# Side work of a dense attention paced by TensorE time, products in column strips, and smaller steps in the experts' router

**Profile.** How to read it: one execution, slowest core, us unless ns; L and a number is a source line. 1 busy time by engine, 2 the same in 40 slices (tenths; PEclk the granted TensorE clock), 3 DMA queues, 4 the chain that set the end, 5 groups by cost and what they waited for, 6 DMA issues and landing times. The chain is left out here.

```text
span 14832.5 us, 275382 instructions
## 1 busy us (share of the span) xinstructions
PE 12839.3 (87%) x107154; PEld 4394.1 (30%) x107154; DVE 6102.4 (41%) x15052; ACT 11367.3 (77%) x14143; POOL 1447.6 (10%) x1173
## 2 busy tenths in 40 slices
PE   5689989989998999899898989988777799997888
PEld 3432323323232322223232323222111333333222
DVE  5554444434343433434333434431100544444665
ACT  0078898898988898888988888899998576763333
POOL 1110000000000000000000000000000000002333
PEclk7699999999999999999999999999999798988999
DMA  0000000000000000000000000000000000002222
GB/s 17 14 7 9 8 11 7 7 12 8 8 7 10 8 9 10 10 7 8 12 8 8 6 10 11 7 9 5 4 1 7 9 16 17 12 12 49 60 53 51
DMA packets 550583, 201.51 MB, mean 14 GB/s; under 512 B 515111, under 2 KB 524434, under 8 KB 549266
## 3 DMA queue, kind: packets, MB, share of 16 engines
q1 hardware_dynamic: 549266, 183.28, 5.8%
HBM read 123.59 MB, written 59.85 MB: 12 GB/s over the span
## 5 line engine op out<-in xcount | busy, mean ns | idle before, releaser
L1278 ACT ACTIVATE probs<-ring 128x898 f32<-128x898 f32 (+1 forms) x11200 | 9326.9, 942 | 1035.7 <-PE ring L1229 1012.1
L1213 PE MATMUL acc<-probs,v 128*5 128x449 f32 x44800 | 5350.6, 546 | 755.0 <-ACT probs L1278 678.8
L1229 PE MATMUL ring<-qt,kt 32*128 32x449 bf16 (+1 forms) x22400 | 2258.1, 362 | 155.9 <-ACT probs L1278 147.3
L1229 PEld LDWEIGHTS ring<-qt,kt 32*128 32x128 bf16 (+1 forms) x22400 | 636.0, 91 | 4547.0 <-ACT probs L1278 3734.0
L1908 ACT ACTIVATE ca_probs<-ca_ring 128x1024 f32<-128x1024 f32 (+4 forms) x1744 | 1268.0, 781 | 594.6 <-PE ca_ring L1853 407.8
L1213 PEld LDWEIGHTS acc<-probs,v 128*5 128x5 f32 x44800 | 709.7, 85 | 2173.7 <-issue 2107.6
L2309 ACT ACTIVATE moe_gate<-moe_ps_a 128x512 f32<-128x512 f32 (+1 forms) x672 | 369.0, 551 | 847.1 <-PE moe_ps_b L2270 843.8
L613 POOL TENSOR_TENSOR arena<-arena,hm 128x392 f32<-128x392 f32 x512 | 438.5, 887 | 4355.1 <-DVE arena L708 4313.4
L2269 PE MATMUL moe_ps_a<-moe_f,moe_w_all 64*64 64x512 f32 (+3 forms) x1792 | 694.8, 605 | 187.8 <-DVE moe_hid L2206 163.6
L1853 PE MATMUL ca_ring<-ca_qkt 128*128 128x512 bf16 (+4 forms) x3488 | 769.1, 337 | 16.0 <-ACT ca_probs L1908 14.4
L1875 PE MATMUL ca_acc<-ca_probs,ca_v 128*17 128x512 f32 (+4 forms) x6976 | 741.8, 501 | 29.9 <-issue 29.3
(11 more groups left out here) (346 smaller groups left out, 12142.9 us busy)
## 6 DMA issues: line engine op xcount, KB each, us to landing
moe_spread<-shares SPq DMA_DIRECT2D x48, 1024.0 KB
ca_x<-seq SPq DMA_DIRECT2D x16, 800.0 KB, 5.5
w_x<-tokens SPq DMA_DIRECT2D x512, 12.2 KB
tokens<-arena SPq DMA_DIRECT2D x512, 12.2 KB
w_x<-padded SPq DMA_DIRECT2D x512, 12.2 KB
padded<-arena SPq DMA_DIRECT2D x512, 12.2 KB
x<-seq SPq DMA_DIRECT2D x8, 800.0 KB, 5.5
moe_x<-x SPq DMA_DIRECT2D x8, 800.0 KB, 9.7
```

The source lines that it names most:

```text
L1213: ins = mm.matmul(acc[32 * h:32 * h + D + 1, 0:WIDTHS[qb]], v[b % 2][0:keys_of(t), t, 4 * hg + h, :], probs[0:keys_of(t), h % 2, 0:WIDTHS[ ...
L1229: ins = mm.matmul(ring[0:keys_of(t), n % RING, h % 2, 0:WIDTHS[qb]], kt[s % 2][rows, t * P:t * P + keys_of(t)], qt[s % 2][rows, qb * WIDE: ...
L1278: sc.activation(pb[n % PROBS][0:keys_of(t), :, 0:width], ring[0:keys_of(t), n % RING, :, 0:width], ACT.Exp).then_inc(exp_done, 1)
```

**Starting point.**

| | before |
|---|---|
| median of 3 | 14836.94 us (14825.19 to 14849.95) |
| the profiled execution | 14834.8 us, span 14832.5 us |
| TensorE busy | 12839.3 us, 87% |
| ScalarE busy | 11367.3 us, 77% |
| VectorE busy | 6102.4 us, 41% |
| GpSimd busy | 1447.6 us, 10% |

**Reference program.**

```python
h = tokens(x)                  # 8 images, patches to 56x56 tokens of 64 channels; two Swin blocks:
                               #   x = x + proj(softmax(q k^T + bias [+ mask]) v);  x = x + w2 gelu(w1 norm(x))
h = concat([cls_tok, h], 1)    # 3137 tokens
h = h + attn(layernorm(h))     # 16 heads of 4, dense softmax over 3137 keys
h = h + ffn(layernorm(h))      # causal attention (4 heads of 16), then 8 experts, the best 2 of each token:
                               #   out += weights[:, e] * ((silu(f @ w1[e].T) * (f @ w3[e].T)) @ w2[e].T)
```

**Change tried.** The product with v puts v2 in the weights and writes the four head pairs of a pair of windows to four column strips of 32, already transposed; a 0/1 mask ("own") keeps each window's half when VectorE evicts. So the probabilities are divided by their sums before they are turned (w_norm), the separate turn of the output (w_ot) goes, and the bias of the projection is added to the residual in w_square. The product with v is one unit instead of two, w_v two instead of one. The down product of the perceptron writes its two halves of the sum to two column strips, which m_back adds through a stacked identity. Slots are dealt by a table of TensorE times instead of their number, at most one with a product per step, and the sums of a block come at step 3 instead of 1. In the experts the router's picks are ten slots instead of three, with the same operations, and the product on GpSimd is made for one expert at a time.

```diff
+COST = {"p_mm": 0.84, "w_xt": 0.55, "w_qk": 1.01, "w_v": 0.6, "w_sc": 0.86, "w_pt": 0.59, "w_pv": 1.0, "w_pr": 1.07,
+        "m_xt": 0.53, "m_up": 0.95, "m_down": 0.86, "m_back": 0.6, "xt": 0.56, "qkv": 0.82, "turn": 0.4, "ot": 0.53, "proj": 0.56}
+QUIET = 0.4
+SUMS_AT = 3
+def cost(slot):
+    return sum(COST[e[0]] for e in slot if e[0] in COST) or QUIET
...
-        slots.append([("w_v", n)] + [("w_square", n + 1)] * more)
-        slots += [[("w_sc", n, 0)], [("w_sc", n, 1)], [("w_sc", n, 2), ("w_exp", n, 0)], [("w_sc", n, 3)],
-                  [("w_pt", n, 0), ("w_exp", n, 1)], [("w_pt", n, 1)] + [("w_scale", n + 1)] * more, [("w_pv", n, 0)],
-                  [("w_pt", n, 2)], [("w_pt", n, 3)], [("w_pv", n, 1)]]
+        slots += [[("w_sc", n, 0)], [("w_sc", n, 1)] + [("w_square", n + 1)] * more, [("w_sc", n, 2), ("w_exp", n, 0)], [("w_sc", n, 3)],
+                  [("w_v", n, 0), ("w_exp", n, 1), ("w_norm", n, 0)], [("w_v", n, 1), ("w_norm", n, 1)], [("w_pt", n, 0), ("w_norm", n, 2)],
+                  [("w_pt", n, 1), ("w_norm", n, 3)], [("w_pt", n, 2)] + [("w_scale", n + 1)] * more, [("w_pt", n, 3)], [("w_pv", n)]]
...
-        at, of, taken = 0, BLOCKS * (TILES - 2), 0
+        whole, spent = sum(map(cost, mixed)), 0.0
+        at, of, taken = 0, BLOCKS * (TILES - 2) + (s == 0), 0
...
-                if t == 1 and (s or qb):
+                if t == SUMS_AT and (s or qb):
                     events.append(("sums", s * BLOCKS + qb - 1))
-                if t >= 2:
+                elif t >= 1:
                     at += 1
-                    while taken < at * total // of:
+                    busy = False
+                    while taken < total and (at == of or spent + cost(mixed[taken]) / 2 <= whole * at / of):
+                        banked = any(e[0] in COST for e in mixed[taken])
+                        if banked and busy and at < of:
+                            break
+                        busy = busy or banked
                         events += mixed[taken]
+                        spent += cost(mixed[taken])
                         taken += 1
...
+                def w_norm(n, p):
+                    at = pr[:, p, :, 0:NW]
+                    dve.wait_ge(w_exp_ready, START + 2 * n + p // 2 + 1)
+                    steps.link(vec.reduce_sum(den[:, p, :], at, AX.X))
+                    steps.link(vec.reciprocal(den[:, p, :], den[:, p, :]))
+                    vec.tensor_tensor(at, at, bcast(den[:, p, :], NW), ALU.mult).then_inc(w_norm_ready, 1)
...
-                            ins = mm.matmul(bank(u)[:, col:col + 2 * VW], pt[p][:, h, :], v2[:, 2 * p:2 * p + 2, h, :], start=True, stop=True)
+                            ins = mm.matmul(bank(u)[32 * h:32 * h + 32, p * P:(p + 1) * P], v2[:, p, h, :, :].rearrange("p w d -> p (w d)"), pt[p][:, h, :],
+                                            start=True, stop=True)
...
-                        ins = mm.matmul(bank(u)[0:C, 0:GROUP * TP], w2[m % 2][:, k, :], hid[g][:, k, :], start=(k == 0), stop=(k == HK - 1))
+                        ins = mm.matmul(bank(u)[C * k:C * k + C, 0:GROUP * TP], w2[m % 2][:, k, :], hid[g][:, k, :], start=True, stop=True)
...
-    return slots + [[("most", b)], [], [("pick", b, 0)], [("pick", b, 1)], [("pick", b, 2)], [("wt", b)], [("base", b)], []]
+    return slots + [[("most", b)], []] + [[("pick", b, i)] for i in range(PICKS)] + [[("wt", b)], [("base", b)], []]
...
-                    pw.tensor_tensor(fe[nb % 2][C:P, :, 0:width], spread_[nb % 2][C:P, :, 0:width], whole, ALU.mult).then_inc(fe_ready, 1)
+                    for e in range(E):
+                        pw.tensor_tensor(fe[nb % 2][C:P, e, 0:width], spread_[nb % 2][C:P, e, 0:width], f[b % 2][C:P, q * QW:q * QW + width],
+                                         ALU.mult).then_inc(fe_ready, 1)
...
-                    if k == 0:
-                        pe.wait_ge(fe_ready, START + nb + 1)
+                    if k % 3 < 2:
+                        pe.wait_ge(fe_ready, START + E * nb + (k * P + P - 1) * E // HIDDEN + 1)
```

More of the change, by code:

```diff
@@ L147 @@
 HP = SH // 2
-VW = 2 * SD + 2
+VW = 2 * SD
 TP, GROUP = 112, 4
@@ L152 @@
 FILL_BANKS = 2 * RING
-BANKED = ("p_mm", "w_xt", "w_qk", "w_v", "w_sc", "w_pt", "w_pv", "w_ot", "w_pr", "m_xt", "m_up", "m_down", "m_back", "sums", "xt",
+BANKED = ("p_mm", "w_xt", "w_qk", "w_v", "w_sc", "w_pt", "w_pv", "w_pr", "m_xt", "m_up", "m_down", "m_back", "sums", "xt",
           "qkv", "turn", "ot", "proj")
@@ L262, in front_shares @@
         span = [s for s in range(HG * (b - 1) - 1, HG * (b - 1) + HG - 1) if s >= 0]
-        own = [len(beside_slots(s)) for s in span]
-        level = (len(slots) + sum(own)) / len(span)
+        own = [sum(map(cost, beside_slots(s))) for s in span]
+        level = (sum(map(cost, slots)) + sum(own)) / len(span)
         at = 0
         for n, s in enumerate(span):
-            to = len(slots) if n == len(span) - 1 else at + max(round(level - own[n]), 0)
+            to, room = at, level - own[n]
+            while to < len(slots) and (n == len(span) - 1 or room > cost(slots[to]) / 2):
+                room -= cost(slots[to])
+                to += 1
             shares[s] = slots[at:to]
@@ L332, in tower @@
         w_col = both("w_col", [C, 2])
-        wq, wk, wv, wo = (both(n, [P, C]) for n in ("wq", "wk", "wv", "wo"))
+        wq, wk, wv, wo, bo = (both(n, [P, C]) for n in ("wq", "wk", "wv", "wo", "bo"))
+        own = sb("own", [P, P])
         hm = sb("hm", [P, SH])
@@ L349, in tower @@
         k_sb = piece[3].rearrange("p (w t) -> p w t", t=SLOT)
-        on, *w_y = (t.rearrange("p (w c) -> p w c", c=C) for t in piece[4:7])
+        w_y = [t.rearrange("p (w c) -> p w c", c=C) for t in piece[4:6]]
         hid = [arena[:, g * HK * GROUP * TP:(g + 1) * HK * GROUP * TP].rearrange("p (k t) -> p k t", k=HK) for g in range(GROUPS_M)]
         mtab = piece[0].rearrange("p (a b n) -> p a b n", a=2, b=2)
-        v2 = sb("v2", [P, 8, HP, VW])
+        v2 = sb("v2", [P, PAIRS, HP, 2, VW])
         mx = sb("mx", [P, PAIRS, SH])
         pr = sb("pr", [P, PAIRS, SH, SLOT])
-        rden = sb("rden", [P, 8, 2])
+        den = sb("den", [P, PAIRS, SH])
         w_ot = sb("w_ot", [P, PAIRS, P])
@@ L360, in tower @@
         w1, w2 = both("w1", [P, HK, P]), both("w2", [P, HK, C])
-        b2 = both("b2", [C, 1])
-        m_yt = [w_xs4[0:C, 2 * u:2 * u + 2, :, :].rearrange("c a w t -> c (a w t)")[:, 0:GROUP * TP] for u in range(2)]
+        b2 = both("b2", [P, 1])
+        fold = sb("fold", [P, C])
+        m_yt = [w_xs4[:, 2 * u:2 * u + 2, :, :].rearrange("c a w t -> c (a w t)")[:, 0:GROUP * TP] for u in range(2)]
         m_xs = both("m_xs", [TP, GROUP, C])
@@ L418, in tower @@
         tok_view = lambda b: tokens.rearrange("(b n p) c -> b p n c", b=B, p=TP)[b]
-        padded_fills = [(w[C:P, :], 0.0) for pair in (wq, wk, wv, wo) for w in pair] + [(w[C:P, :, :], 0.0) for w in w1]
+        padded_fills = [(w[C:P, :], 0.0) for pair in (wq, wk, wv) for w in pair] + [(w[C:P, :, :], 0.0) for w in w1] + [(w[C:P, :], 0.0) for w in b2]
         fills = (padded_fills + [(half[:, :], -0.5), (ht[C:K, :], 1.0), (ot[C:K, :], 1.0), (kt[0][:, :], 0.0)]
@@ L422, in tower @@
                  + [(t[:, :, :, :], 0.0) for t in slots] + [(slots[1][:, :, :, 24:27], 1.0), (acc_sb[:, :], 0.0)]
-                 + [(t[:, :, :], 0.0) for t in w_x] + [(pr[:, :, :, :], 0.0), (w_ht[C:P, :, :], 0.0), (w_ot[C:P, :, :], 0.0),
-                    (qs[:, :, :, :], 0.0), (w_ht[C:K, :, :], 1.0), (w_ot[C:K, :, :], 1.0), (v2[:, :, :, :], 0.0),
-                    (v2[0:SLOT, :, :, 2 * SD:2 * SD + 1], 1.0), (v2[SLOT:P, :, :, 2 * SD + 1:VW], 1.0),
+                 + [(t[:, :, :], 0.0) for t in w_x] + [(pr[:, :, :, :], 0.0), (w_ht[C:P, :, :], 0.0),
+                    (qs[:, :, :, :], 0.0), (w_ht[C:K, :, :], 1.0), (v2[:, :, :, :, :], 0.0),
                     (m_ht[C:P, :], 0.0), (m_ht[C:K, :], 1.0)])
@@ L436, in tower @@
             tables += [(w_col[i][:, :], a[f"norm1_{i}"]), (wq[i][0:K, :], a[f"wq_{i}"]), (wk[i][0:K, :], a[f"wk_{i}"]),
-                       (wv[i][0:K, :], a[f"wv_{i}"]), (wo[i][0:K, :], a[f"wproj_{i}"]), (m_col[i][:, :], a[f"norm2_{i}"]),
+                       (wv[i][0:K, :], a[f"wv_{i}"]), (bo[i][:, :], a[f"bproj_{i}"]), (m_col[i][:, :], a[f"norm2_{i}"]),
                        (w1[i][0:K, :, :], a[f"w1_{i}"].rearrange("k (h p) -> k h p", p=P)), (w2[i][:, :, :], a[f"w2_{i}"]),
-                       (b2[i][:, :], a[f"b2_{i}"].rearrange("o c -> c o"))]
+                       (b2[i][0:C, :], a[f"b2_{i}"].rearrange("o c -> c o")), (fold[C * i:C * i + C, :], a["ident"][0:C, 0:C])]
+            tables += [(wo[i][r * VW:(r + 1) * VW, :], a[f"wproj_{i}"][r // 2 * VW:(r // 2 + 1) * VW, :]) for r in range(P // VW)]
+        tables.append((own[:, :], a["own"]))
         CONSTS = 16 * len(tables)
@@ L688, in w_square @@
                 def w_square(n):
+                    layer = place(n)[1]
```

(76 more changed lines are left out.)

23 lines of the change are left out of this document (10 added, 13 removed).

**Predicted.** TensorE and ScalarE were taken to share the dense stage's load, neither full. Some 525 us of TensorE time there, about 90 us from short router bursts and some 7 us from the product in parts gave 14,230 us, range 13,950 to 14,560.

**Outcome.** Faster: a run takes 5.1% less time than it did.

The changed kernel takes 14077.37 us (median of 4, 14071.32 to 14083.8) against 14840.49 us of the kernel before beside it: ratio 0.9487, 95% interval 0.9474 to 0.9501. The profiled executions differ by 756.7 us (14832.5 and 14075.8 us of span).

| stage | before | after | difference |
|---|---|---|---|
| front of the first image | 804.7 | 802.6 | -2.1 |
| dense stage | 10625.1 | 10062.7 | -562.4 |
| causal attention | 2058.7 | 2064.4 | +5.7 |
| experts | 1344.0 | 1146.1 | -197.9 |

What follows compares the result with a forecast made beforehand.

Steps and rivals of the forecast that it cites:

- What bounds the dense stage: Units beside dense attention: TensorE and ScalarE share the load, neither full; with TensorE time removed, ScalarE would be busy 95%.
- The floor of ScalarE's work: Dense attention with units beside it: ScalarE's own 1787 us per 2000 us stretch, a floor 850 us lower over 4725 steps.
- 525 us of TensorE time: Dense attention with units: 115 us saved per 2000 us stretch, 525 us in all if TensorE's idle share stays.
- The product with v in strips: Window units beside dense attention: four column strips cut TensorE time per row of windows from 3.95 to 0.55 us.
- The down product: Perceptron units beside dense attention: 1.72 us a group on TensorE halves in two strips, saving 0.86 us.
- The turn of the output: Window units beside dense attention: this separate TensorE step goes, saving 0.63 us per row of windows.
- the spacing: Dense attention: spacing units by cost, with later sums, should allow ScalarE 95% busy and could give more; no separate size.
- the router's long bursts: Experts: they make TensorE wait 163.6 us for VectorE's gated product; short ones should save about 90 us.
- the product in eight parts: Experts: splitting this product saves some 7 us, once.
- The front: Nearly serial front of the first image: gains on TensorE, loses on VectorE, about nothing in all.
- The rival: Dense steps: normalising before the turn holds the side bank near 1.3 us, 438 times; 570 us lost, 14,950 us; slower 0.08.

**Why the prediction was right, and where its steps were not.**

The time forecast was 14,230 us and 14077.37 us were measured: the direction was right and the gain larger than said. Its mechanism held in the dense stage, though with wrong sizes; its mechanism for the experts did not.

- **What bounds the dense stage.** The forecast: both engines share the load, TensorE is to be relieved, and ScalarE would then be busy 95%. Measured: 1900.2 of 2000 us, 95.0%. The main cause of the whole result is this: ScalarE waited 1012.1 us for scores in the kernel before and 440.4 us after, and the dense stage fell from 10625.1 to 10062.7 us, which is 562 of the 757 us. That ScalarE came out at 95% is luck in part: the forecast got there with a saving of TensorE time that was not made, and with the strips alone ScalarE is busy 1846.6 of 2000 us, 92%. The floor of ScalarE's work, said to lie 850 us lower, lies (2000 - 1786.6) x 4.57 = 975 us lower; 850 us is what TensorE's idle time gives.
- **How much TensorE time goes.** The forecast summed 525 us of TensorE time and took it as the gain; at an unchanged idle share, which it assumed, that would have been 525 / 0.907 = 579 us (TensorE was busy 90.7% of the stretch). The busy time of these products fell by 383 us. Three prices were off. The product with v in strips was put at 0.55 us a row of windows and takes 121.7 / 112 = 1.09 us: a multiplication in fp32 stands in the trace as two instructions (the 16 of a row as 32, as the rows of the old product already showed), and the sum multiplied the price of one instruction by 16. The table of costs in the changed kernel itself has 1.0 us for this product. The down product was to halve from 1.72 us a group and takes 98.3 / 98 = 1.00 us. And the adding of its two halves, left out of the sum, went from 42.4 to 97.9 us in all. The turn of the output was priced right: 70.4 / 112 = 0.63 us.
- **What the dealing gives.** The forecast said the spacing "should allow" the gain and "could give more", without a number. With the strips alone, units dealt by number, the dense stage gains 309 us; with the dealing alone 12 us, no more than the spread between executions; with both 562 us. So 253 us hang on the two together. Of these, 106 us are the sums at step 3: put back to step 1, TensorE again waits 118.3 us for VectorE's copy of the accumulator. The other 147 us are the even dealing. The dealing alone failed in part because the old units were too long for it: with the product with v cut from units of 2.0 us to units of 1.0, and w_v in two, it gains 125 us instead of 12 (some 90 us between the two by the medians), with the same products on TensorE. Short units are thus a gain of their own, beside the TensorE time that the strips save. In part it failed by the clock: the dealing alone took 82 us from TensorE's idle time, but TensorE's busy time rose by 70 us at a granted clock of 0.97 instead of 0.98, for a reason that stays open.
- **The experts.** This step failed. The forecast put TensorE's 163.6 us of waits down to the router's long bursts, said short ones save about 90 us, and gave the product in eight parts 7 us. The stage gained 197.9 us. With the product in one instruction again, and the short router steps kept, TensorE waits 159.0 us and the stage takes 1340.3 us, within the spread between executions the 1344.0 us of before; with the three long router steps and the product in parts it takes 1201.6 us. What made the waits was GpSimd's 9 us product, which held VectorE's products of two SBUF operands until it ended, and the gated product behind them. Only when that is gone do the short router steps count, 55.5 us.
- **The front.** Forecast as about nothing, and 2.1 us shorter, within the spread: TensorE's busy time fell there from 456.8 to 380.5 us and VectorE's rose from 453.0 to 506.7 us.
- **The other side.** The rival, that the division before the turn would hold up the side bank 438 times for 1.3 us, was priced rightly by the instruction (0.557 + 0.203 + 0.569 = 1.33 us) and did not come true beside the dense attention: there TensorE's largest wait for VectorE is 56.8 us, and it is for the copy of the accumulator. It is seen in the front alone, where nothing else is there to do: TensorE waits 139.4 us for divided probabilities.

So two errors partly met: too much TensorE time counted, too little for the dealing and the experts. That the forecast's 525 us for the dense stage come near the measured 562 is luck; without the dealing, which had no price in the sum, it would have been 309.

Between the kernel with short units and the dealing but without strips (dense stage 10500.4 us) and the changed kernel (10062.7 us) lie 437.7 us, more than the 383 us of TensorE time saved against the kernel before. TensorE's busy time tells why: it is 9543.6 us in the first and 9117.2 in the second, 426 us less. Cut into four units the old product with v takes 482.4 us instead of 444.0.

**What to carry to other kernels.**

Where two engines are both near 90% busy and the buffers between them hold little (a step and a half here), look at the length of the longest inserted unit beside the sum: here cutting it gave what an even dealing of the long units had not. Ahead of putting a wait on the engine that is named, look at its instructions of one line for a maximum far above the median (7.37 against 0.42 us here): here that engine was itself held, and another engine's long instruction was the thing to cut. A change that gives nothing alone can give much beside another (the dealing 12 and 253 us, the short router steps 3.7 and 55.5), so test the four combinations.

**What the runs showed of the hardware.**

A VectorE product with two operands in SBUF that begins while GpSimd's product runs as one instruction lasts until that product ends: in the kernel before all 28 of them end 0.1 to 0.3 us after it. The product of x and its scale takes up to 7.37 us there, where its median is 0.42 us, and 1.50 us at most when GpSimd's instructions take 1.21 us each. The tile view of both kernels (shortest, median and longest, in ns):

```profile
L2144 DVE TENSOR_TENSOR moe_xs<-moe_x,moe_rstd x112: 211/417/7366, 13496.2 to 14626.5; 128x256 f32<-128x256 f32 x96, 128x64 f32<-128x64 f32 x16
```

```profile
L2155 DVE TENSOR_TENSOR moe_xs<-moe_x,moe_rstd x112: 216/420/1504, 12937.9 to 13867.4; 128x256 f32<-128x256 f32 x96, 128x64 f32<-128x64 f32 x16
```

The gated product with an operand in PSUM keeps its 0.63 us in the mean in the kernel before, the changed one and both runs on the experts, and the 14 reductions and reciprocals with one operand that begin in GpSimd's time in the kernel before take 0.36 us at most. The Trainium skill, "SBUF — State Buffer", section "SBUF: two separate sides", says that a VectorE instruction with two SBUF operands and a GpSimd instruction that reads SBUF share a pair of ports, and that the one that starts first keeps it for its whole length. The trace agrees for the product in one instruction (5.72 us, ended with GpSimd's 9.01 us). The parts do not hand over at once each time: a product of x with itself lasted 4.4 us once in the changed kernel, more than one part's length.

The parts cost GpSimd itself more, 513.8 us instead of 449.4 us, and TensorE waits for them only once, 13.2 us at the start (20.8 us before). In the experts the granted clock rose with TensorE's waits gone, from 0.90 to 0.96 over the stage, and with the product in one instruction and 159.0 us of waits it is 0.91 again. In the stretch from 13040 to 13860 us, where TensorE is busy 792.2 of 820 us, it is 0.99 of the 2.4 GHz level, while from 13600 to 14600 us of the kernel before, with 142.0 us of waits ahead of the gate's products, it is 0.91, a mean between the levels of 1.2 and 2.4 GHz. Over the stage the same product takes 582 instead of 605 ns in the mean and TensorE is busy 1065.8 instead of 1121.8 us, so up to 56 of the 198 us came with the clock.

In the dense stage the clock fell with a short wait. With the dealing alone, TensorE waited 3.24 us for ScalarE until 3433.18 us, and its granted clock, 1.00 from 3420 to 3432 us, was 0.51 from 3432 to 3446 us, the level of 1.2 GHz: there the eight products that weigh a step took 1.95 and 1.68 us instead of 0.94.
